# A decoder layer on eight cores: gates from products of 80 columns, the keys' share in token order, and the zero products spread anew

## The diff under test

The keys' share is now made in token order at once: for each token tile, two products of `k_t` with `wkv` go into bank 3, and the bias is put there first by one product of a row of ones with the bias row. The copy `kvt` on ScalarE and the eight turning products are gone. Three tiles' keys products stand ahead of the turned queries, the fourth between the two pairs. Every product of the gates now reads five blocks of 16 weight columns at once (80 columns), of which only the first 16 results are read; the other 64 go to columns of the bank that are never read. `wkv` is padded with zeros to allow this. GpSimd's copy of the values to `cv` waits until all normalised queries are written. The zero products are spread anew: one ahead of the first turned queries is gone, one more stands ahead of the gates' products, and behind the scores there are 3, 3, 4 and 4 in place of 1, 1, 3 and 3.

```diff
+GW = 5 * 2 * NH
-        wkv = sb("wkv", [P, KT, 2 * NH])
-        gb = sb("gb", [2 * NH, 1])
-        kvt = sb("kvt", [2 * NH, L])
+        wkv = sb("wkv", [P, 6, 2 * NH])
+        gb = sb("gb", [1, 2 * NH])
+        def gate_sums():
+
+            return bank[3][:, 0:NT * GW].rearrange("p (c n) -> p c n", c=NT)[:, :, 0:2 * NH]
...
-            sp.dma_start(gb[:], t_in["gate_b"].unsqueeze(1), allow_slow_non_contiguous=True).then_inc(s_gate, 16)
+            sp.dma_start(gb[:], t_in["gate_b"].unsqueeze(0)).then_inc(s_gate, 16)
...
-            pool.tensor_tensor(wkv[:], wg[:, KT:2 * KT], wg[:, 2 * KT:3 * KT], ALU.add).then_inc(s_wkv, 1)
+            pool.memset(wkv[:, KT:6], 0.0)
+            pool.tensor_tensor(wkv[:, 0:KT], wg[:, KT:2 * KT], wg[:, 2 * KT:3 * KT], ALU.add).then_inc(s_wkv, 1)
...
             pool.wait_ge(s_ctx, 16)
+            pool.wait_ge(s_qn, NT)
             pool.tensor_copy(cv[:, :, :, 0:DH], ctx[:].rearrange("p t (h e) -> p t h e", h=NH))
...
-            act.wait_ge(s_gate, 32)
-            act.wait_ge(s_kvp, 1)
-            act.activation(kvt[:], bank[3][0:2 * NH, :], ACT.Identity, bias=gb[:, 0:1]).then_inc(s_kvt, 1)
...
-            act.activation(th[:], bank[3][:, 0:NT * 2 * NH].rearrange("p (c n) -> p c n", c=NT), ACT.Exp, scale=2.0 / CAP).then_inc(s_th, 1)
+            act.activation(th[:], gate_sums(), ACT.Exp, scale=2.0 / CAP).then_inc(s_th, 1)
...
                 for k in range(KT):
-                    last = pe.matmul(bank[3][:, c * 2 * NH:(c + 1) * 2 * NH], q_t[:, k, c * P:(c + 1) * P], wg[:, k],
-                                     start=False, stop=(k == KT - 1), skip_group_check=True)
+                    last = pe.matmul(bank[3][:, c * GW:(c + 1) * GW], q_t[:, k, c * P:(c + 1) * P],
+                                     wg[:, k:k + 5].rearrange("p a n -> p (a n)"), start=False, stop=(k == KT - 1),
+                                     skip_group_check=True)
...
-            def keys_gates():
-
-                pe.wait_ge(s_wkv, 1)
-                pe.wait_ge(s_keys, 16)
+            def gate_biases():
+
+                pe.wait_ge(s_gate, 32)
+                pe.matmul(gate_sums(), ones[0:1], gb[:].unsqueeze(1).to_broadcast([1, NT, 2 * NH]), start=True, stop=False,
+                          skip_group_check=True)
+
+            def keys_gates(c):
+
                 for k in range(KT):
-                    last = pe.matmul(bank[3][0:2 * NH, :], wkv[:, k], k_t[:, k], start=(k == 0), stop=(k == KT - 1))
-                last.then_inc(s_kvp, 1)
-
-            def keys_gates_turned():
-
-                pe.wait_ge(s_kvt, 1)
-                for c in range(NT):
-                    pe.matmul(bank[3][:, c * 2 * NH:(c + 1) * 2 * NH], kvt[:, c * P:(c + 1) * P], ident[0:2 * NH, 0:2 * NH],
-                              start=(c == 0), stop=False, skip_group_check=True)
+                    pe.matmul(bank[3][:, c * GW:(c + 1) * GW], k_t[:, k, c * P:(c + 1) * P],
+                              wkv[:, k:k + 5].rearrange("p a n -> p (a n)"), start=False, stop=False, skip_group_check=True)
...
-            keys_gates()
-            stay_awake(1, 7)
+            gate_biases()
+            pe.wait_ge(s_wkv, 1)
+            pe.wait_ge(s_keys, 16)
+            for c in range(NT - 1):
+                keys_gates(c)
 
             for i, t in enumerate(UNFOLDED):
                 if i == 2:
-                    keys_gates_turned()
+                    keys_gates(NT - 1)
...
-            stay_awake(1, 2)
+            stay_awake(2, 2)
...
             scores(0, 1)
-            stay_awake(1, 7)
+            stay_awake(3, 7)
             pe.wait_ge(s_gi, 1)
             rows(pre[:, :, 0:NH], 6).then_inc(s_rowi, 1)
-            stay_awake(1, 7)
+            stay_awake(3, 7)
             pe.wait_ge(s_lsg, 1)
             rows(lsg[:], 2).then_inc(s_rowf, 1)
             scores(2, 3)
-            stay_awake(3, 7)
+            stay_awake(4, 7)
             scores(4, 5)
-            stay_awake(3, 7)
+            stay_awake(4, 7)
             scores(6, 7)
```

More of the change, by code:

```diff
@@ L305, in decoder_layer @@
         s_wkv, s_gain, s_floor = sem("s_wkv"), sem("s_gain"), sem("s_floor")
-        s_kvp, s_kvt = sem("s_kvp"), sem("s_kvt")
         s_feat, s_silu, s_fold = sem("s_feat"), sem("s_silu"), sem("s_fold")
```

## What the kernel has to compute

```python
# per batch element: x [512, 256], ctx [512, 256]
x = x + hyena_attn(layernorm(x), W_in, W_out, f_w1, f_b1, f_w2, f_b2)   # two FFT convolutions with gates, then W_out
x = x + mlstm(layernorm(x), ctx, ctx, ifgate_w, ifgate_b, outnorm_w)
x = x + ffn(layernorm(x), W1, b1, W2, b2)                               # ternary weights, relu, 256 -> 1024 -> 256

def mlstm(q, k, v, ifgate_w, ifgate_b, outnorm_w):      # k and v are both ctx
    pre = concatenate([q, k, v], -1) @ ifgate_w.T + ifgate_b     # ifgate_w [16, 768]
    pre = 15 * tanh(pre / 15)
    i_pre, f_pre = pre[:, :8], pre[:, 8:]
    lf = cumsum(log_sigmoid(f_pre))
    # decay matrix from lf and i_pre, scores q k^T * decay, causal, normalised; then values, and a norm for each head
```

## Where the time went without the edit

| what | measured |
|---|---|
| profiled span, slowest core (core 4) | 123.9 us |
| spans of cores 0 to 7 | 121.9, 123.7, 121.8, 117.8, 123.9, 117.5, 118.0, 121.8 us |
| mean granted TensorE clock of cores 0 to 7 | 0.916, 0.945, 0.944, 0.986, 0.917, 0.985, 0.957, 0.944 |
| busy on core 4: TensorE, VectorE, ScalarE, GpSimd | 92%, 69%, 44%, 27% |
| zero products (L716) on core 4 | 26, 11.8 us busy |
| last value projection (L913) ends, gates' products (L872) begin, core 4 | about 59.4 and 64.11 us |
| four products of 132 columns, f32 (L1001), in the chain that ended last | 0.55 us |

### Profiler output for the unedited kernel

One profiled execution on the slowest core, in us unless ns is written; L12 is line 12 of the kernel. 1 busy time (PEld: TensorE's weight loads), 2 busy tenths in 40 slices (PEclk: granted clock), 3 DMA queues, 4 the chain that ended last, 5 costly groups with the idle time before them and its releaser, 6 DMA issues.

```text
span 123.9 us, 1861 instructions; the slowest of 8 cores (117.5 to 123.9 us)
## 1 busy us (share of the span) xinstructions
PE 114.3 (92%) x659; PEld 89.8 (72%) x663; DVE 85.0 (69%) x214; ACT 54.4 (44%) x112; POOL 33.1 (27%) x53
## 2 busy tenths in 40 slices
PE   6999999999999979989998899899999579899990
PEld 2544588688885669868377555789999569699980
DVE  4680497298639697989776893447299858973842
ACT  4020530501721695088422066057357048584960
POOL 4220026024256042241730024036040221206100
PEclk9999999999999999999999555589999855999999
DMA  3999999999840000000000000000000000000022
GB/s 89 158 307 310 217 227 293 287 242 261 249 37 0 0 0 5 0 0 0 0 3 0 5 0 3 0 0 0 0 8 0 0 0 0 0 5 0 0 85 85
DMA packets 7649, 8.90 MB, mean 72 GB/s; under 512 B 2516, under 2 KB 6358, under 8 KB 7640
## 3 DMA queue, kind: packets, MB, share of 16 engines
q1 hardware_dynamic: 7200, 8.71, 26.2%
q0 software_dynamic: 288, 0.07, 0.7%
q10 hardware_dynamic: 152, 0.01, 0.1%
HBM read 8.33 MB, written 0.52 MB: 71 GB/s over the span
## 4 chain that ended last, share of the span: by engine, by line
PE 72%; DVE 16%; ACT 5%; issue 4%; POOL 1%; DVEq 1%; ACTq 0%
PE bank L716 7%; PE bank L793 7%; PE bank L1101 6%; PE bank L771 6%; PE bank L947 5%; PE bank L825 4%; PE bank L809 4%; PE bank L757 3%; PE bank L734 3%; PE bank L913 3%; PE bank L836 3%; PE bank L1088 2%; PE bank L1024 2%; PE bank L722 2%; PE bank L872 2%
## 5 line engine op out<-in xcount | busy, mean ns | idle before, releaser
L716 PE MATMUL bank<-awake 128*128 128x512 bf16 x26 | 11.8, 579 | 1.6 <-DVE awake L1133 1.2
L418 POOL TENSOR_TENSOR spec<-prod 128x256 f32<-128x256 f32 x8 | 5.8, 730 | 17.6 <-DVE prod L1227 11.6
L1227 DVE TENSOR_TENSOR prod<-bank,filt 128x512 f32<-128x512 f32 x8 | 5.5, 689 | 6.1 <-ACT filt L528 3.1
L1460 DVE TENSOR_TENSOR ffl<-ff,ffh 128x256 fp32r<-128x256 f32 x16 | 7.0, 460 | 3.9 <-ACT ff L709 3.6
L706 ACT ACTIVATE ffh<-bank,b1c 128x256 fp32r<-128x256 f32 x16 | 7.8, 486 | 3.8 <-PE bank L1088 1.8
L410 POOL TENSOR_TENSOR rstd<-var,half 128x2 f32<-128x2 f32 x6 | 4.5, 758 | 17.9 <-DVE var L1146 17.9
L1477 DVE SCALAR_TENSOR_TENSOR pmat<-bank,sc 128x512 f32<-128x512 f32 x8 | 5.5, 690 | 4.5 <-ACT bank L641 2.8
L1088 PE MATMUL bank<-x3h,w1q 128*128 128x256 f32 x32 | 7.3, 327 | 0.6 <-ACT x3h L692 0.6
L947 PEld LDWEIGHTS bank<-q_t,k_t 32*128 32x128 f32 x64 | 6.3, 288 | 2.1 <-issue 1.3
L709 ACT ACTIVATE ff<-bank,b1c 128x256 f32<-128x256 f32 x16 | 7.8, 485 | 0.0
L1024 PE MATMUL bank<-cv,pmat 128*128 128x33 f32 x64 | 7.7, 271 | 0.0
(11 more groups left out here) (214 smaller groups left out, 276.7 us busy)
## 6 DMA issues: line engine op xcount, KB each, us to landing
w1n<-in_w_t_dram SPq DMA_DIRECT2D x1, 1024.0 KB, 18.8
w2n<-in_w_t_dram SPq DMA_DIRECT2D x1, 1024.0 KB, 21.4
win<-in_w_in_t_dram SPq DMA_DIRECT2D x1, 768.0 KB, 9.3
fwd<-table_fwd_dram SPq DMA_DIRECT2D x1, 768.0 KB, 14.3
inv<-table_inv_dram SPq DMA_DIRECT2D x1, 768.0 KB, 16.9
sums<-table_sums_dram SPq DMA_DIRECT2D x1, 514.0 KB, 7.4
res<-in_x_dram SPq DMA_DIRECT2D x2, 256.0 KB, 3.5
diffs<-table_diffs_dram SPq DMA_DIRECT2D x1, 512.0 KB, 8.1
```

The costliest lines, as they stand in the source:

```text
L418: pool.tensor_tensor(spec[:, g % 2, 0], m[:, 0], m[:, 1], ALU.subtract).then_inc(s_specc, 1)
L716: pe.matmul(bank[where][:], awake[:, 0:P], awake[:], start=True, stop=True)
L1227: dve.tensor_tensor(m[:, 0:2], both, filt[:, o, j:j + FJ + 1:FJ], ALU.mult).then_inc(s_m, 1)
L1460: dve.tensor_tensor(ffl[:, n % 4], ff[:, n % 4], ffh[:, n % 4].bitcast(F32), ALU.subtract).then_inc(s_fl, 1)
```

## Forecast, written ahead of the run

TensorE was taken as the bound, with its granted clock deciding by how much: 125.75 - 1.0 (path) - 4.3 - 0.2 (clock) + 0.4 (zero products) = 120.7, plus 0.3 for later falls: 121.0 us, range 119.0 to 125.6.

## Measured

Faster: a run takes 5.2% less time than it did.

| | before | after |
|---|---|---|
| median | 126.0 us (124.77 to 126.28, 4 runs) | 119.79 us (118.77 to 121.03, 4 runs) |
| ratio after to before | | 0.9479, 95% interval 0.9319 to 0.9639 |
| span of the slowest core, profiled | 123.9 us | 118.5 us (that execution: 120.35 us) |
| spans of cores 0 to 7 | in the table of before | 117.4, 117.5, 115.8, 117.6, 118.5, 115.7, 115.0, 117.0 us |
| mean granted clock, cores 0 to 7 | in the table of before | 0.985, 0.985, 0.971, 0.985, 0.938, 0.970, 0.985, 0.985 |

The kernel became about 5% faster. The ratio leaves out executions in which one die ran slower at a lower clock, such as the one of 121.03 us, so it is not the quotient of the two medians. The stretches of the kernel after show why; first core 3, then core 4, the same stretch as in the earlier trace rows.

What follows compares the result with a forecast made beforehand.

Steps and rivals of the forecast that it cites:

- the path: From the second normalised queries to the gates' products: without copy and turning products ahead, these start about 1.0 us earlier.
- the clock: TensorE after the gates' products: denser products keep its clock up or make the fall short, -4.3 and -0.2 us.
- the weight loads, not the columns, set the pace: Gates' products: at 80 columns they should cost the same 1.93 us, as weight loads set the 0.12 us each.
- the value copy: Second pair of normalised queries: 1.50 us beside the copy, first 0.74 without; moving the copy behind gives back 0.76.
- the turning products: Keys' share: 1.06 us of these held the second turned queries until 63.06; four products of about 0.12 each replace them.
- The added zero products: Six, 0.2 us each at full clock: first four fall into waits for the gate chain, last two cost +0.4.
- The short fall: Clock at 0.50 for some 3 us on cores 3, 5 and 6; its absence counted as -0.2 us.
- later falls on more cores: A fall around 97 us, as on cores 0, 4 and 6, may come on more cores: +0.3 us.
- The strongest way to the other side: One core keeps the long fall, added zero products at 0.42 us each: 126.7 us; some long fall one in four.

## Afterwards

### Why the prediction was right in the main, and which terms of it were off

The forecast was that the wide gates' products would keep TensorE's clock up, or make its fall short, and that the path would lose about 1 us: 121.0 us, range 119.0 to 125.6. It came to 119.79 us, from 126.0. "The stretch" below is the time from the end of the last value projection to the first decay product, the first of the products that build the decay matrix.

**The main cause is the clock.** Before the change the granted clock fell to 0.50 (1.2 GHz in place of 2.4) on all eight cores between 64 and 68 us, within 1.8 us of the end of the gates' products of 16 columns. Three cores were back after some 3.4 us, and five stayed there for about 13.6 us, where the forecast had 12. After the change no core falls between 62 and 90 us. The change of the queries' products alone from 16 to 80 columns, in the kernel before, took away the fall on all eight cores and brought the median to 121.59 us from 125.95. The stretch took 15.58 us on every core, where the kernel before took 19.83 on the cores that set its time: 4.25 us of the 5.33 us that it lost. The rest is the earlier start, 1.17, less 0.09 for the added zero products. What follows the stretch was 0.7 us shorter after (median of the eight cores 44.3 and 43.6 us); its first decay products no longer run at half clock. The forecast had 4.5 us for the clock: 4.3 between a long and a short fall, read from the spans of such cores, and 0.2 for the short one.

**Why the width costs nothing.** The forecast said that the weight loads, not the columns, set the pace. The sixteen products took 1.93 us at 16 columns and 1.98 at 80, and their weight loads were busy 1.86 us in both, 0.12 us each. The Trainium skill, "TensorE: Matmul & The Clock Gate", section "LDWEIGHTS (loading the stationary operand)", gives a load's time by its 128 columns as 128 / 1.2, an estimate of 107 ns; the trace has 116 ns, 9% more. That holds at the full clock, at which both were read.

**The path.** The forecast had 1.0 us for the earlier start of the gates' products, 0.76 of it from the value copy. The start moved from 4.69 to 3.53 us after the last value projection, 1.16 us. With the copy put back where it was, the start was 4.19 and the stretch 0.59 us longer: the copy gives 0.66 us of the start, and the remaining 0.5 is, by difference and not by a run of its own, left for the turning products and the ScalarE copy that are gone. The mechanism of the copy was right: the second pair of normalised queries takes 1.50 us beside it and 0.73 without.

**The added zero products were mis-sized.** The forecast let the first four of six fall into waits and charged the last two at 0.4 us, as if TensorE set the end of the stretch. With the seven that the change adds taken out (it drops one elsewhere, hence six) the stretch was 14.41 us and with them 14.50, so they cost 0.09. The first decay product waits for a result of VectorE, which is ready 14.26 us after the last value projection in either kernel. The two zero products that were charged put TensorE's last work ahead of it 0.43 us later and the decay product only 0.09: the rest filled a wait for VectorE. In the kernel before, where the clock still falls, the same seven do cost: a short fall then took 1.4 us of the stretch in place of 0.5.

**The short fall was mis-sized too.** The forecast gave 0.2 us for its absence; it was 16.04 - 15.58 = 0.5 us. The forecast also added 0.3 us for later falls on more cores; they came on all eight, but what they cost stays open, between nothing and 0.4 us (below). The path (0.2 too small), the zero products and the short fall (0.3 each) and at most 0.3 for later falls make up 0.8 to 1.1 of the 1.2 us between 121.0 and 119.79; the rest lies within the spread of the executions, 118.77 to 121.03.

**Which part holds the clock.** The wide products are enough by themselves; the added zero products help. With the changed kernel's products back at 16 columns but all zero products in place, two of eight cores fell, shortly, and the median was 120.33 us. With 80 columns and the old zero products none fell, 120.22 us. With neither, five of eight fell, three of them long, 123.08 us, and in each of its five executions a core spanned 120.7 us or more, in none of the changed kernel and of the two others just named more than 119.5. So in the changed kernel either is nearly enough; 80 columns are the only part that was enough by itself in the kernel before, where the added zero products alone left falls on six cores and 124.64 us. The medians of 119.79, 120.22 and 120.33 us lie too near to each other for a verdict between those three kernels. Why, without both, some cores fall long and others of the same execution not at all was not settled. When a core comes to the stretch does not tell: with neither part, cores that came at 57.62 and 57.80 us fell long and one that came at 57.70 not at all. Where the fall begins does go with its length: in the kernel before about 0.2 to 0.5 us behind the end of the gates' products on the three cores where it was short and 1.4 to 1.7 us behind on the five where it was long, and with neither part 0.5 to 0.6 and 1.3 to 1.8. No run here set that time.

**The strongest way to the other side** in the forecast was a long fall left on one core of eight, with the added zero products at half rate. It did not come: no core of the changed kernel falls in this stretch in the profiled execution, and in no execution does a core span more than 119.2 us.

### What to carry to other kernels

Where products of few columns stand in a row and the granted clock falls behind them, widen them with columns that nobody reads, as long as the weight loads set their pace: here five times the columns cost 0.05 us and gave back 4.25 us of the stretch. Read the granted clock on every core, and measure the stretch from one fixed instruction to another on each of them; the slowest core sets the time, and the lengths of such a stretch come in steps (14.5, 15.6, 16.0, 19.8 us here) that name their cause. What a filler product costs depends on the clock that the changed kernel will have: the same seven cost 0.09 us where the clock held, and 0.96 us beside a short fall (17.00 - 16.04). The chain that the profile follows back does not show it, as it runs through TensorE and its zero products even in the kernel where taking seven of them out gave 0.09 us.

### What the runs showed of the hardware that was not expected

- TensorE's busy time did not foretell the fall. Core 4 before was busy for 1.89 us of the 2.00 from 64 to 66 us and then fell; with wide products alone it was busy for 2.00 and then, from 66 to 68 us, for only 1.38 of 2.00, and kept 1.00. The Trainium skill, "TensorE: Matmul & The Clock Gate", section "What's actually happening", says that the clock gate goes by how busy the array has been recently; by these rows the busy time of the profile is not that measure, as the products' width alone decided over the fall at nearly the same busy time of these products (1.93 and 1.98 us).
- One kernel shows different falls on its eight cores. With 16 columns and the old zero products it had 18.66 us for the stretch on one core and 14.35 on another of the same execution.
- Another fall of the clock stands where TensorE waits for VectorE's statistics ahead of the feed-forward layer. Core 4 after:

```profile
92.00:94.00 2.00, 0.61 (x5) 0.46 (x5) 1.62 (x6) 0.00 (x0) 0.72 (x1) 0.89 0.00 0
94.00:96.00 2.00, 1.37 (x7) 1.00 (x6) 1.03 (x4) 0.66 (x2) 0.00 (x0) 0.50 0.00 0
96.00:98.00 2.00, 2.00 (x11) 2.00 (x11) 1.72 (x7) 1.68 (x5) 1.32 (x2) 0.50 0.00 0
```

  Before, three cores of eight had it (0, 4 and 6); after, all eight, and yet from the first decay product to the end they took 43.5 to 43.9 us, no more than the 43.6 and 43.9 of cores 5 and 3 before, which had no fall there. Elsewhere it shows: before, among the cores with a long first fall, the two with this one (0 and 4) took 44.7 us and the three without it 44.3 to 44.4; and in the kernel before with wide products alone three cores where it lasted some 3 us took 43.6 us and five where it lasted some 7 us 43.9 to 44.2. So its cost lies between nothing and 0.4 us, and no run here isolates it.
- GpSimd's own small product on the gains took 0.88 us before and 1.82 after, beside VectorE's clipping of `w2n`, which took 1.22 and 1.30. Nothing waits for it in the trace.
